# Two expert routings in one fused transformer kernel: choosing experts by maximum and lowest index, running counts on TensorE, a shorter row list

### What is the reference?

```python
# third block: 8 experts, 2 per token, at most cap = 640 tokens each
logits = xt @ w_g                                   # 2048 x 8
top_v, top_i = jax.lax.top_k(logits, 2)             # ties: lowest index first
probs = softmax over the two chosen logits
exp_rank = cumsum over (first choices of all tokens, then second choices) - 1
exp_mask = exp_mask * (exp_rank < cap)              # late tokens are dropped
h = gelu(exp_batches @ c_fc); exp_out = h @ c_proj
out = sum over both choices of probs * exp_out

# fourth block: 16 experts in 4 groups, 4 per token, no capacity
scores = sigmoid(x @ gate_w.T); sfc = scores + gate_bias
keep the 2 groups with the largest sum of their best two; others -> 0
_, topk_idx = jax.lax.top_k(tmp, 4); weights = scores of these, normalised
y = sum over 4 of w * (silu(x @ gate) * (x @ up)) @ down, plus a shared expert
```

### Which lines change?

- Choosing: `dve_take` replaces the ranking of all pairs in both routings. For each pick it takes the maximum over the experts, marks the equal ones, gives each mark the key (index - 128) and every other 0, takes the least key, marks the expert that has it, and adds -1e30 to that value before the next pick. The third block makes two picks (masks now bf16), the fourth four. The group ranking of the fourth block stays.
- Running sums: `pe_positions` has TensorE add, for each tile position, the ranks within the tile and the counts of all earlier tile positions, by products of shifted widths that accumulate in one PSUM area. The doubling steps on VectorE go. The constants `ones16` and `upto16` are made at the start.
- Row list: the high one-hot gets a third copy, and its product with the tile number moves to GpSimd (`pool_onehots`). TensorE waits for four `tables` signals instead of two. A separate column tells the second choices, so that `dve_rows` needs no rounding to split it off. `slots2` gets a tile of zeros at its start, and the stored tokens follow it in one DMA.
- In `dve_route2` the difference of the two chosen logits is now signalled ahead of `dve_context3_scaled`.

```diff
+        def dve_take(ch, val, picks, tops, e, signal=None):
...
+            for k, (pick, top) in enumerate(zip(picks, tops)):
+                ch.link(v.tensor_reduce(top, val, AX, ALU.max))
+                ch.link(v.tensor_tensor(key, val, over(top), ALU.is_equal))
+                ch.link(v.scalar_tensor_tensor(out=key, in0=place, scalar=-float(P), in1=key, op0=ALU.add, op1=ALU.mult))
+                ch.link(v.tensor_reduce(least, key, AX, ALU.min))
+                ins = v.tensor_tensor(pick, key, over(least), ALU.is_equal)
+                if signal is not None and k == len(picks) - 1:
+                    ins.then_inc(signal, 1)
+                    return
+                ch.link(ins)
+                ch.link(v.scalar_tensor_tensor(out=val, in0=pick, scalar=NEG, in1=val, op0=ALU.mult, op1=ALU.add))
...
         def dve_onehots(ch, lows, highs, low, high, n, nh, signal):
...
-            ch.link(V.tensor_tensor(highs[:, :, 0, :], highs[:, :, 1, :],
-                                    counting[:, 1:n + 1].unsqueeze(2).to_broadcast([P, n, nh]), ALU.mult))
-            V.tensor_scalar(highs[:, :, 1, :], highs[:, :, 1, :], lane_f, None, ALU.mult)
+            V.tensor_scalar(highs[:, :, 1, :], highs[:, :, 2, :], lane_f, None, ALU.mult).then_inc(signal, 1)
...
+        def pool_onehots(highs, n, nh, signal):
+
+            for k in range(n // NT):
+                ins = nc.gpsimd.tensor_tensor(highs[:, k * NT:(k + 1) * NT, 0, :], highs[:, k * NT:(k + 1) * NT, 2, :],
+                                              counting[:, 1:NT + 1].unsqueeze(2).to_broadcast([P, NT, nh]), ALU.mult)
+            ins.then_inc(signal, 1)
...
+        def pe_positions(to, chosen, n, e):
+
+            for d in range(n):
+                ins = nc.tensor.matmul(to[:, d * e:n * e], ones16[:, :] if d else upto16[:, :], chosen[:, 0:(n - d) * e],
+                                       start=d == 0, stop=d == n - 1)
             return ins
 
+        def pe_rows(pe, to, lows, highs, n, nh):
+
+            order = list(range(NT, n)) + list(range(NT))
+            for i in order:
+                w = 3 if i >= NT else 2
+                ins = nc.tensor.matmul(to[:, 0:w * nh], lows[:, i, :], highs[:, i, 0:w].rearrange("p w h -> p (w h)"),
+                                       start=i == NT, stop=i == NT - 1)
+            return ins
...
         def dve_rows(ch, psum, nh, whole, from_row, to_row, temp, signal):
...
+            ch.link(V.tensor_copy(rows, psum[:, nh:2 * nh]))
+            V.scalar_tensor_tensor(out=from_row, in0=psum[:, 0:nh], scalar=float(P), in1=rows, op0=ALU.mult, op1=ALU.add
+                                   ).then_inc(signal, 1)
+            ch.link(V.scalar_tensor_tensor(out=rows, in0=psum[:, 0:nh], scalar=float(P), in1=rows, op0=ALU.mult, op1=ALU.add))
+            ch.link(V.tensor_scalar(hole, rows, 0.0, None, ALU.is_equal))
+            V.tensor_tensor(hole, hole, away, ALU.mult)
+            ch.link(V.scalar_tensor_tensor(out=rows, in0=psum[:, 2 * nh:3 * nh], scalar=float(B * T), in1=rows,
+                                           op0=ALU.mult, op1=ALU.add))
+            V.scalar_tensor_tensor(out=to_row, in0=hole, scalar=-float(P), in1=rows, op0=ALU.add, op1=ALU.add
+                                   ).then_inc(signal, 1)
...
+            dve_take(ch, val, [mk[:, k] for k in range(2)], [top2[:, k] for k in range(2)], E2, s["tables"])
...
+            ch.link(V.tensor_tensor(pos, PS[:, 2, 2 * P:4 * P], masks, ALU.mult))
             dve_context3_features(v)
...
+            dve_take(ch, sfc, [onehot[:, k] for k in range(TOPK3)], TOPK3 * [top], E3)
+            V.tensor_scalar(chosen3.rearrange("p (t e) -> p t e", e=E3), sfc, NEG / 2, None, ALU.is_lt).then_inc(s["chosen"], 1)
...
+            ch.link(V.tensor_copy(count, PS[:, 1, 0:E3]))
+            ch.link(V.tensor_copy(pos, PS[:, 0, 0:NT * E3]))
...
+            pool.wait_ge(s["tables"], 2)
+            pool_onehots(high2, 2 * NT, HI2, s["tables"])
+            pool.wait_ge(s["kept"], 16)
+            pool.wait_ge(ld["zeroed"], 48)
             pool.wait_ge(s["slots"], 1)
...
-            pe.wait_ge(s2m["tables"], 2)
+            pe.wait_ge(s2m["tables"], 4)
...
+            for t in range(NT):
+                nc.tensor.matmul(PS[:, 1, 0:E3], ones16[:, :], chosen3[:, t * E3:(t + 1) * E3], start=t == 0, stop=t == NT - 1)
+            pe_positions(PS[:, 0, 0:NT * E3], chosen3, NT, E3).then_inc(s3m["rank_psum"], 1)
```

More of the change, by code:

```diff
@@ L1746, in dve_rows @@
             V = nc.vector
-            rows, hole, past, away = temp(nh), temp(nh), temp(nh), temp(nh)
+            rows, hole, away = temp(nh), temp(nh), temp(nh)
             V.tensor_scalar(away, hole_u[:, 0:nh], float(whole + P), None, ALU.add)
[L1749 to L1757, removed]
+            ch.link(V.tensor_copy(rows, psum[:, nh:2 * nh]))
[8 more added lines that the diff above has]
+                                   ).then_inc(signal, 1)
         def dve_route2(v, base):
@@ L1767, in dve_route2 @@
             ch.link(V.tensor_copy(val, lg2.rearrange("p (t e) -> p t e", e=E2)))
-            rank = temp(NT * E2).rearrange("p (t e) -> p t e", e=E2)
-            dve_rank(ch, val, rank, E2)
-            masks = temp(2 * NT * E2)
+            masks = temp(NT * E2).bitcast(BF16)
             mk = masks.rearrange("p (k t e) -> p k t e", k=2, e=E2)
[L1772 to L1778, removed]
             top2 = temp(2 * NT).rearrange("p (k t) -> p k t", k=2)
-            ch.link(V.tensor_tensor(t4, mk, val.unsqueeze(1).to_broadcast([P, 2, NT, E2]), ALU.mult))
-            ch.link(V.tensor_reduce(top2, t4, AX, ALU.add))
+            dve_take(ch, val, [mk[:, k] for k in range(2)], [top2[:, k] for k in range(2)], E2, s["tables"])
             diff, ed, pk = temp(NT), temp(NT), temp(2 * NT).rearrange("p (k t) -> p k t", k=2)
             V.tensor_tensor(diff, top2[:, 1], top2[:, 0], ALU.subtract).then_inc(s["diff"], 1)
+            dve_context3_scaled(v)
             nseg = 2 * NT
-            buf, rank_here = [temp(nseg * E2), temp(nseg * E2)], temp(nseg * E2)
-            tot = temp(nseg * E2)
+            pos = temp(nseg * E2)
             v.wait_ge(s["table_psum"], 1)
-            V.tensor_copy(tot, PS[:, 3, 2 * P:4 * P])
-            ch.link(V.tensor_copy(rank_here, PS[:, 2, 2 * P:4 * P]))
+            ch.link(V.tensor_tensor(pos, PS[:, 2, 2 * P:4 * P], masks, ALU.mult))
             dve_context3_features(v)
@@ L1795, in dve_route2 @@
             ch.link(V.tensor_tensor(pk[:, 1], pk[:, 0], diff, ALU.mult))
[L1796 to L1805, removed]
             m4 = masks.rearrange("p (s e) -> p s e", e=E2)
@@ L1860, in dve_route3 @@
             ch.link(V.tensor_tensor(grp, grp, grank.unsqueeze(2).to_broadcast([P, NT * ng, eg]), ALU.mult))
[L1861 to L1865, removed]
             onehot, picked = (gtile[:, i * TOPK3 * NT * E3:(i + 1) * TOPK3 * NT * E3] for i in range(2))
             onehot, picked = (z.rearrange("p (k t e) -> p k t e", k=TOPK3, e=E3) for z in (onehot, picked))
-            for k in range(TOPK3):
-                ins = V.tensor_scalar(onehot[:, k], rank, float(k), None, ALU.is_equal)
-            ch.link(ins)
+            top = temp(NT)
+            dve_take(ch, sfc, [onehot[:, k] for k in range(TOPK3)], TOPK3 * [top], E3)
+            V.tensor_scalar(chosen3.rearrange("p (t e) -> p t e", e=E3), sfc, NEG / 2, None, ALU.is_lt).then_inc(s["chosen"], 1)
             ch.link(V.tensor_tensor(picked, onehot, score.unsqueeze(1).to_broadcast([P, TOPK3, NT, E3]), ALU.mult))
@@ L1882, in dve_route3 @@
             v.wait_ge(s["rank_psum"], 1)
[L1883 to L1895, removed]
+            pos, count = temp(NT * E3), temp(E3)
+            ch.link(V.tensor_copy(count, PS[:, 1, 0:E3]))
+            ch.link(V.tensor_copy(pos, PS[:, 0, 0:NT * E3]))
             slots = ST3 * P
@@ L2905, in _ @@
             g.tensor_copy(ident16[:, :], ident)
+            g.tensor_copy(ones16[:, :], ones)
+            g.tensor_copy(upto16[:, :], region("upto"))
             link(g.tensor_copy(causal16[:, :], region("causal")))
@@ L3078, in _ @@
             pe.wait_ge(s2m["tables"], 1)
-            masks = temps[:, 2 * NT * E2:4 * NT * E2]
-            nc.tensor.matmul(PS[:, 2, 2 * P:4 * P], region("upto"), masks, start=True, stop=True)
-            nc.tensor.matmul(PS[:, 3, 2 * P:4 * P], ones, masks, start=True, stop=True
-                             ).then_inc(s2m["table_psum"], 1)
+            masks = temps[:, NT * E2:2 * NT * E2].bitcast(BF16)
+            pe_positions(PS[:, 2, 2 * P:4 * P], masks, 2 * NT, E2).then_inc(s2m["table_psum"], 1)
             pe_context3(pe)
-            pe.wait_ge(s2m["tables"], 2)
+            pe.wait_ge(s2m["tables"], 4)
             pe.wait_ge(s3k["kv_ready"], 2 * kv3["heads"])
-            pe_rows(pe, PS[:, 1, 2 * P:2 * P + 2 * HI2], low2, high2, 2 * NT).then_inc(s2m["table_psum"], 1)
```

(1 more changed line is left out.)

37 lines of the change are left out of this document (18 added, 19 removed).

### What does the profiler show before the change?

The page is one execution under the profiler, slowest core; times in us unless marked ns, Lnnn a source line. Parts: engine busy times, 40 slices in busy tenths (PEclk is TensorE's granted clock), DMA queues, the critical chain, the costliest instruction groups (busy, mean ns, idle before and its releaser), DMA issues. The chain is left out here.

```text
span 2825.8 us, 32102 instructions
## 1 busy us (share of the span) xinstructions
PE 2428.0 (86%) x11530; PEld 1620.9 (57%) x11530; DVE 1312.3 (46%) x2762; ACT 895.3 (32%) x1996; POOL 666.4 (24%) x750
## 2 busy tenths in 40 slices
PE   6898978879689679996899979999978388999995
PEld 3455654546447557774444656444656247888873
DVE  5766256652645711112857363756353622333325
ACT  2444235542253212221556232546231011111110
POOL 3033331213103022221010221010220172222236
PEclk8989999999799789998999989999989599999998
DMA  9000000000002222211000000000000134555533
GB/s 358 27 1 1 0 1 1 1 1 1 8 0 102 74 108 97 96 62 54 16 1 1 0 1 1 1 1 1 1 1 1 66 124 165 199 199 203 192 123 117
DMA packets 63428, 170.02 MB, mean 60 GB/s; under 512 B 6528, under 2 KB 44928, under 8 KB 55232
## 3 DMA queue, kind: packets, MB, share of 16 engines
q0 software_dynamic: 20512, 91.97, 9.5%
q1 hardware_dynamic: 42800, 76.53, 7.6%
HBM read 121.81 MB, written 46.66 MB: 60 GB/s over the span
## 5 line engine op out<-in xcount | busy, mean ns | idle before, releaser
L641 ACT ACTIVATE arena<-PS,arena 128x512 f32<-128x512 f32 (+3 forms) x512 | 305.7, 605 | 206.3 <-DVE arena L684 173.2
L684 DVE TENSOR_REDUCE arena<-PS 128x1 f32<-128x512 f32 (+3 forms) x512 | 272.8, 583 | 137.0 <-PE PS L586 85.8
L580 PE MATMUL PS<-arena 64*128 64x512 f32 (+3 forms) x1024 | 293.0, 564 | 32.0 <-ACT arena L641 21.4
L2263 PE MATMUL PS<-arena 128*128 128x256 f32 (+1 forms) x1128 | 252.6, 380 | 0.9 <-DVE arena L2301 0.9
L2263 PEld LDWEIGHTS PS<-arena 128*128 128x128 f32 (+1 forms) x1128 | 204.8, 182 | 40.0 <-issue 1.3
L292 POOL TENSOR_TENSOR arena<-arena 128x4 f32<-128x4 f32 x41 | 46.9, 1145 | 757.2 <-DVE arena L303 443.3
L580 PEld LDWEIGHTS PS<-arena 64*128 64x128 f32 x1024 | 103.8, 187 | 144.8 <-ACT arena L641 95.9
L610 PE MATMUL PS<-arena 128*128 128x128 f32 x1280 | 172.7, 280 | 14.7 <-ACT arena L641 12.8
L865 POOL TENSOR_TENSOR arena<-arena 128x512 f32<-128x512 f32 (+2 forms) x108 | 88.7, 825 | 383.6 <-ACT arena L836 378.0
L610 PEld LDWEIGHTS PS<-arena 128*128 128x128 f32 x1280 | 139.2, 142 | 68.3 <-ACT arena L641 48.0
L977 PE MATMUL PS<-arena 128*128 128x512 f32 x384 | 168.0, 594 | 3.1 <-ACT arena L994 3.1
(11 more groups left out here) (370 smaller groups left out, 3920.5 us busy)
## 6 DMA issues: line engine op xcount, KB each, us to landing
arena<-e SPq DMA_DIRECT2D x8, 2048.0 KB, 8.6
slots<-zeros SPq DMA_DIRECT2D x1, 12032.0 KB, 66.7
arena<-slots SPq DMA_DIRECT2D x47, 256.0 KB, 3.5
yslots<-arena POOLq DMA_DIRECT2D x47, 256.0 KB, 2.6
arena<-w3a SPq DMA_DIRECT2D x1, 4106.0 KB, 12.5
yslots<-zeros SPq DMA_DIRECT2D x1, 4096.0 KB, 32.5
arena<-w3b SPq DMA_DIRECT2D x1, 3593.0 KB, 20.3
arena<-yslots SPq DMA_DIRECT2D x6, 512.0 KB, 5.5
```

The source lines that it names most:

```text
L580: ins = nc.tensor.matmul(PS[:, hh, 0:w], q[:, t * P:(t + 1) * P], k[:, 0:w], start=True, stop=not cfg["causal"])
L641: nc.scalar.activation(PRB[m % 6][:, 0:w], PS[:, hh, 0:w], ACT.Exp, bias=nmax[:, m:m + 1], accum_out=rsum[:, col:col + 1]).then_inc(s["pro ...
L684: nc.vector.tensor_reduce(nmax[:, m:m + 1], PS[:, hh, 0:w], AX, ALU.max, negate=True).then_inc(s["nmax"], 1)
L2263: ins = nc.tensor.matmul(PS[0:n, 2 * c + up, 0:BN], wbuf3[i][:, off:off + n], xsT3[i][:, k, :], start=k == 0, stop=k == KC - 1)
```

### How long did it take before?

| | |
|---|---|
| median of 3 runs | 2828.3 us (2823.27 to 2828.5) |
| profiled execution | 2827.73 us, its span 2825.8 us |
| TensorE busy | 2428.0 us (86% of the span) |
| VectorE busy | 1312.3 us (46%) |
| ScalarE busy | 895.3 us (32%) |
| GpSimd busy | 666.4 us (24%) |
| mean granted TensorE clock | 0.929 of full speed |

### What was predicted before the run?

TensorE sets most of the time but stands nearly still during both routings' VectorE chains. The profiled 2827.73 us less 15.1 (routing 3) and 4.3 (routing 2) gives 2808.3, stated as 2808.5 us; range 2802 to 2814 us.

### Faster or slower?

Run time went down by 0.69%.

| | before | after |
|---|---|---|
| median | 2825.78 us of 4 runs (2819.93 to 2828.5) | 2805.45 us of 4 runs (2803.22 to 2808.44) |
| profiled execution | 2827.73 us, span 2825.8 us | 2808.44 us, span 2806.5 us |
| mean granted TensorE clock | 0.929 | 0.931 |

The ratio is 0.9931 with a 95% interval of 0.9911 to 0.9952: faster by 0.7%, some 20 us, and the interval excludes 1. The forecast was 2808.5 us, range 2802 to 2814.

A forecast was written before the change was run, and what follows sets the result against it.

The forecast's parts named there:

- Routing 3: In `dve_route3`: choosing in turn saves 12.2 us and shifted sums on TensorE 2.9 us, 15.1 us in all.
- rival of dear linked steps: In `dve_take`: 35 linked steps cost more than their rows; 0.55 us extra each cancels the gain; chance 0.05.
- Routing 2: In `dve_route2`: shorter chain up to TensorE's restart, with GpSimd's products waiting for the large comparison; 4.3 us saved.
- The running count and the four transposes: Routing 2, ahead of the context features: 32 TensorE count products 3.8 to 4.1 us, then transposes 0.95 us.
- the 2.5 to 3.5 that were to show it: Sign in routing 2: GpSimd's two multiplications end 2.5 to 3.5 us behind VectorE's large comparison.
- Rival (1): Routing 2's one-hots: GpSimd runs beside the large comparison, so 7.4 us are saved, 2805.3 us in all; chance 0.20.
- Row products: Routing 2's row list on TensorE: 16 products of 120 columns and 16 of 80, 2.9 us instead of 2.3.
- row list: End of routing 2: VectorE's eight new instructions behind the row products take 1.4 us, where twelve took 2.27 us.
- The edits put at nothing: Two bf16 constants, small zero fill, merged store of kept rows and GpSimd's additional wait: no cost on the path.
- Rival (2): Behind routing 2: TensorE's restart hangs on transfers whose end does not move; only routing 3 pays, 2812.6 us; chance 0.08.
- head start: Behind routing 2: first gathers get ahead of SyncE's loads a little, worth 0 to 1 us, taken as 0.1.
- The sum: Whole kernel: 15.1 us from routing 3 and 4.3 us from routing 2, taken off the profiled 2827.73 us.

The follow-up runs named there:

- the experiment with the product first: Kernel after, with VectorE's large comparison waiting until GpSimd has finished both products: 2805.24 us; routing 2's restart after 38.71 us, 0.42 us later.
- The kernel with the slots made in the wait: Kernel after, with the memsets and two mask-only slot instructions ahead of the running count's wait: 2810.45 us; routing 2's restart after 37.46 us, 0.83 us earlier.

### Why was the forecast right, and where its terms were off?

**Routing 3** came out by its terms: 24 steps of 0.42 us, 0.457 us apart; 12.25 us for choosing and 2.95 us for the sums, against 12.2 and 2.9. The rival of dear linked steps falls with that.

**Routing 2** saved 5.7 us, not 4.3: two terms of the forecast were each some 0.7 us too dear, and the others held.

- Choosing took 3.53 us (3.44). The running count and the four transposes were over-priced: the features started 7.68 us after the first step of choosing instead of 8.34. The 32 count products took 3.5 us from start to end, not 3.95, and from their end to the features, over the transposes, it was 0.59 us, where I had taken the old gap of 0.95. VectorE's wait for the count was 2.48 us; I had said some 2. (Of the old choice of the two values two instructions go, not three; they were off the path.)
- GpSimd waited for the comparison, as forecast from the earlier trace rows. Its second product took 1.26 us, not 1.5, and the first ended 1.1 us behind the comparison: TensorE was released 2.40 us behind the comparison's end, not 3.1, just less than the 2.5 to 3.5 that were to show it. The 1.5 us was scaled from an fp32 row and lay inside the stated bounds of 1.0 to 2.5. Rival (1), side by side, had 7.4 us saved; the total comes between, but the trace and the experiment with the product first show that it was wrong in its mechanism. The Trainium skill, "SBUF — State Buffer", section "Who interferes with whom", says that the engine which issues second is blocked until the first is done; the 5.37 against 1.26 us on GpSimd and 1.25 against 0.19 us on VectorE agree.
- Row products 2.82 us (2.9) and row list 1.4 us (1.4) held.
- The edits put at nothing cost nothing that the trace shows: GpSimd's first instruction behind its setup starts at 11.69 us, where it was 11.68, and its idle time ahead of it falls from 1.88 to 1.41 us.

**The transfers behind routing 2.** Rival (2) said that the restart hangs on transfers whose end doesn't move. They do hold it, by 7 us, but as a whole they moved with the list: the list's end came 5.67 us earlier, the restart 5.71 us. What the forecast saw as a head start "worth 0 to 1 us" came to 0.04 us: the first gather is now issued 0.06 us ahead of the loads instead of 0.25 us behind them, and that was not enough to matter.

**What the forecast did not have.** Between the two routings 2.3 us were lost. No line that runs there is changed, except that the gathers read the longer `slots2`, where the empty places of an expert's list now find zeros instead of a token's row. It isn't scatter: the stretch takes 1199.77, 1199.76 and 1199.80 us in the three kernels with the old routing 2 and 1201.7 to 1202.6 us in all seven that have the changed one. Half-way through that stretch, in the attention of the fourth block, one can follow VectorE from a reduction to a feature evacuation. Before:

```profile
1395.38 1.29 DVE L684 TENSOR_REDUCE arena<-PS 128x1 f32<-128x512 f32 x2 [0.44 <-PE PS L580]
...
1434.91 0.81 DVE L1042 TENSOR_SCALAR arena<-PS,arena 128x512 f32<-128x512 f32 x1 [0.75 <-PE PS L320]
```

After:

```profile
1386.97 1.29 DVE L686 TENSOR_REDUCE arena<-PS 128x1 f32<-128x512 f32 x2 [0.44 <-PE PS L582]
...
1429.69 0.81 DVE L1044 TENSOR_SCALAR arena<-PS,arena 128x512 f32<-128x512 f32 x1 [0.75 <-PE PS L322]
```

That is 39.53 us before and 42.72 us after, 3.2 us more; up to there the kernel after had gained 0.9 us on the restart, and past it nothing more moves. The windows view of 16 us within it, equally far behind the restart (stretch, length, busy us and count of PE, PEld, DVE, ACT, POOL, granted clock, DMA), before:

```profile
1404.00:1420.00 16.00, 13.36 (x64) 5.97 (x63) 12.85 (x23) 12.46 (x33) 0.00 (x0) 1.00 0.20 66
```

After:

```profile
1396.50:1412.50 16.00, 13.40 (x48) 7.17 (x48) 11.72 (x21) 10.62 (x30) 0.00 (x0) 0.79 0.20 65
```

In the kernel with the product on VectorE:

```profile
1395.00:1411.00 16.00, 13.42 (x56) 6.42 (x56) 12.73 (x22) 12.03 (x32) 0.00 (x0) 0.89 0.21 66
```

TensorE is equally busy in all three and gets through 64, 48 and 56 instructions: for part of the stretch its clock stood at the lower of its levels, 0.50, in the two changed kernels. A clock of 0.79 over 16 us is 0.21 x 16 = 3.4 us of full speed less, which is about the 3.2 us. In the third kernel it is 1.8 us, and it lost 1.6 us against the kernel before there; another 1.4 us went around a second fall, to 0.50 for 6.7 us from 1784.95 us on, 785 us behind the restart, where the kernels before and after show 1.00. The kernel with the slots made in the wait shows both falls too. The 10 us ahead of the first fall show a clock of 1.00 in all three.

The windows view gives the first fall in each of the seven traces with the changed routing 2 (0.77 or 0.89 over the 15 us from 396 us behind the restart on) and in none of the three with the old one (1.00). The time of the restart isn't the cause: with the loads behind the gathers it comes some 7 us earlier, and both groups keep their stretch, 1202.4 and 1199.8 us. That the changed routing 2 brings the fall rests on this grouping; which part of it does, and how, was not tested, and the cause stays open.

**The sum** of 19.4 us met the 19.3 us between the two profiled executions (20.3 between the medians), but partly by luck: the routings gave 20.9 us, the stretch between them took 2.3 back, and the scatter at both ends gave 0.7.

### What carries over to other kernels?

A chain of linked instructions can be priced from like rows of the trace, to 0.1 us in 15. The errors lie where work changes engine: price the new engine's instruction by its own row, look at what the engines beside it are running when it is released, and check in the trace whether the work that was moved away now ends last. And when the wait behind a chain is longer than the chain's saving, look at which transfers start with it: issuing two loads behind three gathers instead of beside them gave more (7.2 us) than the whole change to that routing (5.7 us).

### What did the runs show of the hardware?

- Three small gathers, the first of them issued within 0.5 us of two loads on another queue, were ready for TensorE 12.9 us after the first was issued, and 5.7 us after it with the loads held back. The Trainium skill, "DMA: Bandwidth & Descriptors", section "Queues, rings and completion order", says that a DMA engine takes turns between its queues packet by packet; that small packets fall behind large ones would follow from it, and the runs agree in direction, but no row here shows the turns.
- The first gather starts 0.94 us behind the end of the list that it reads, `from_row` (987.67 to 988.61 us), and later gathers 0.3 us behind one another. The profile names the later list `to_row` as its releaser, which had ended 0.04 us before, but the kernel's code waits there for the first of the two `slots` signals, that of `from_row`. In the kernel before it is 0.92 us from `from_row` (L1754, which ended at 995.48 us) to the gather: the 0.36 us that I had read from the old last list was that same delay, misread.
- Sixteen bf16 products of 16 columns took 0.60 us in all (L3098) at a granted clock of 0.50, less than 0.04 us each, against the 0.066 us that I had allowed as the most.
